# Attention and feed-forward layer on 8 cores: sink products moved behind the first scores, four V spills added ahead of a row sum

## The chip, the cores and the metric

The kernel runs on all 8 NeuronCores of one Trainium2 chip. The batch has 8 sequences, and each core computes one of them alone; nothing passes between cores. The metric is the time on the device, in microseconds, of the slowest core. Times of several runs are given as a median with the lowest and the highest.

## The reference

The input is x with 8 sequences of 2048 rows and 1024 columns. One layer is computed:

```python
q = x @ w_q.T + b_q          # 129 columns
k = x @ w_k.T + b_k          # 129 columns
v = x @ w_v.T + b_v          # 1024 columns
k_full = concat(k_0, k)      # one more key, the sink
v_full = concat(v_0, v)
attn = softmax(q @ k_full.T)
x1 = layernorm(x + (x + attn @ v_full))
ffn = x1 @ W.T + b + x1 @ (up_aux @ (lora_up @ (lora_down @ down_aux))).T
out = layernorm(x1 + ffn)
```

The queries and keys have 129 columns. 128 of them are done by a matrix product; the last one is a separate term, the key's last column times the query's last column. The sink is a key of its own (`k_0`), with one score for each row.

## The kernel before

All order in this kernel is written out by hand: each engine has one list of instructions, and semaphores tie the lists together. TensorE's list is the body of `tensor` in the listing, VectorE's that of `vector`.

The 2048 rows of a core are 16 tiles of 128 rows. V is computed in 32 units, each one tile by 512 columns, of eight products of 128x128 by 128x512. For the later units the first two products are made early on and set aside in SBUF ("spilled"), since their bank is wanted; the unit then makes the remaining six (`vunit`), and a spilled part is added when the unit is done. `vadd(u)` does that on VectorE (L555). Units 18, 19, 24, 25, 30 and 31 go through ScalarE and GpSimd instead (L731, L926).

PSUM has eight banks of 512 columns. Banks 0 to 3 hold the scores of one tile against 2048 keys, banks 4 to 7 the V units, later on `pv` (the weighted sum of V, L459) and `ffn` (L472). The stretch that the change touches starts at about 64 us. TensorE does there, in this order:

- `qk(3)`, which makes the last 512 columns of Q and K in banks 0 and 1. ScalarE copies them to SBUF: Q first (L721, semaphore `a_qk` at 7), K second (L723, `a_qk` at 8);
- `q_columns` (L392), which puts the queries' last column in bank 2; VectorE copies it to QC (L656, `v_qc`);
- `vunit(17)`, six products;
- `sinks()` (L400): 16 products with one column each, the scores of the sink, in bank 7;
- `scores(0)` (L426): four products, banks 0, 1, 2, 3;
- units 18 to 23, `scores(1)`, units 24 to 29, `scores(2)`, units 30 and 31, then `pv(0, 0)`, and in the middle of `pv(0, 1)` `scores(3)`. `scores(j)` with j from 1 on waits until the exponential of tile j-1 has read the banks (`a_exp`, the accumulator read of L742).

Unit 20 is the first to write bank 7 again and waits for `v_sk`, which VectorE gives when it has read the sinks.

For each tile VectorE does `smax(j)`: `skey(j)` (L561, 128x2048) adds the last column's term to the scores, L568 takes the maximum and L572 takes it together with the sink's. ScalarE then does the exponential (L742) and that of the sink (L744), and VectorE's `row_sum(j)` (L578, L581) makes the reciprocal of the sum from both. Ahead of tile 0, VectorE turns the sinks' products and QC into the sink's scores of all 16 tiles (L662, 128x16). `y_half(i, n)` (L588) adds half of a tile of `pv` to the ring buffer, in which GpSimd must have added the sink's part (L914).

In the middle VectorE's list reads:

```python
vadd(17)
ve.wait_ge(v_qc, 1)
ve.wait_ge(t_sink, 1)
...
smax(1)
vadd(26)
vadd(27)
row_sum(1)
vadd(28)
vadd(29)
smax(2)
```

Of the kernel before, what the change touches and what calls it, by code (L numbers as in the profile page):

```python
# [42 lines left out]
def build_nc():  # L43
# [98 lines left out]
    def bank(b, n=1):  # L142
        return PB[:, b * 512:(b + n) * 512]
# [27 lines left out]
    a_qk, a_e2, a_exp, a_ps = (  # L171
        sem(n) for n in ("a_qk", "a_e2", "a_exp", "a_ps"))
# [7 lines left out]
    with nc.Block() as blk:  # L180
# [71 lines left out]
        def _(te):  # L252
# [51 lines left out]
            def vpair(u, p, first):  # L304

                vmm(VU[u], VBANK[u], 2 * p, first, ND - 1)
                ins = vmm(VU[u], VBANK[u], 2 * p + 1, first, ND - 1)
                if p == 3:
                    ins.then_inc(t_v, 1)
# [39 lines left out]
            def v_moved(u):  # L349
                te.wait_ge(a_v if u in VPOOL else v_v, VDONE[u])  # L350

            def vunit(u):
                if u == 16:
                    te.wait_ge(a_qk, 4)
                elif u == 17:
                    te.wait_ge(v_kb, 1)
                elif u == 20:
                    te.wait_ge(v_sk, 1)
                elif u > 20:
                    v_moved(u - 4)  # L360
                for p in range(1, 4):
                    vpair(u, p, 2)
# [26 lines left out]
            def q_columns():  # L389

                for m in range(4):
                    ins = te.matmul(bank(2)[:, 4 * m:4 * m + 4], KE[:, m * 128:(m + 1) * 128],  # L392
                                    PICK[:, 0:4], start=True, stop=True)
                ins.then_inc(t_qc, 1)

            def sinks():

                te.wait_ge(a_qk, 8)
                for j in range(NT):
                    ins = te.matmul(bank(7)[:, j:j + 1], QT[:, j * 128:(j + 1) * 128],  # L400
                                    K0M[:, 0:1], start=True, stop=True)
                ins.then_inc(t_sink, 1)
# [16 lines left out]
            def scores(j):  # L419
                if j == 0:  # L420
                    te.wait_ge(v_qc, 1)
                    v_moved(16)
                else:
                    te.wait_ge(a_exp, j)
                for n in range(4):
                    ins = te.matmul(bank(n), QT[:, j * 128:(j + 1) * 128],  # L426
                                    KT[:, n * 512:(n + 1) * 512], start=True, stop=True)
                ins.then_inc(t_s, 1)
# [16 lines left out]
            def pv(i, n):  # L445
                if n == 0:
                    te.wait_ge(q_pt[i % 2], 16 * (i // 2 + 1))
                if i >= 1:
                    te.wait_ge(v_y, 2 * (i - 1) + n + 1)
                elif n == 0:  # L450
                    v_moved(29)
                    te.wait_ge(g_v, 2)
                else:
                    v_moved(31)
                    te.wait_ge(g_v, 6)
                for c in range(NT):
                    if i == 0 and n == 1 and c == 8:
                        scores(3)
                    ins = te.matmul(bank(4 + n), PT[i % 4][:, c * 128:(c + 1) * 128],  # L459
                                    VH[:, c * D + n * 512:c * D + (n + 1) * 512],  # L460
                                    start=(c == 0), stop=(c == NT - 1))
                ins.then_inc(t_pv, 1)
# [43 lines left out]
            qk(3)  # L506
            q_columns()
            vunit(17)
            sinks()
            scores(0)  # L510
            for u in range(18, 24):
                vunit(u)
            scores(1)
            for u in range(24, 30):
                vunit(u)
# [17 lines left out]
        def _(ve):  # L533
# [15 lines left out]
            def vadd(u):  # L549

                t, n = VU[u]
                s = VSPILL.index(VU[u])
                ve.wait_ge(t_v, u + 1)
                ve.wait_ge(v_sp if s % 2 else a_sp, s // 2 + 1)
                ve.tensor_tensor(VH[:, t * D + n * 512:t * D + (n + 1) * 512], bank(VBANK[u]),  # L555
                                 SPL[SLOT[s]][:, :], OP.add).then_inc(v_v, 1)

            def skey(j):
                ve.wait_ge(t_s, j + 1)

                ve.scalar_tensor_tensor(bank(0, 4), KB[:, :], QC[:, j:j + 1], bank(0, 4),  # L561
                                        OP.mult, OP.add)
                ve.drain()

            def smax(j):
                if j != 3:
                    skey(j)
                ve.reduce_max(M2[:, 2 * j:2 * j + 1], bank(0, 4), axis=AX)  # L568
                ve.drain()
                if j == 0:  # L570
                    ve.wait_ge(v_sk, 1)
                ve.tensor_reduce(NM[:, j:j + 1], M2[:, 2 * j:2 * j + 2], axis=AX, op=OP.max,  # L572
                                 negate=True).then_inc(v_nm, 1)

            def row_sum(j):

                ve.wait_ge(a_ps, j + 1)
                ve.tensor_scalar(LS[:, j:j + 1], LACC[:, j:j + 1], PS[:, j:j + 1], 2.0,  # L578
                                 OP.add, OP.mult)
                ve.drain()  # L580
                ve.reciprocal(RLH[:, j:j + 1], LS[:, j:j + 1]).then_inc(v_rl, 1)  # L581
# [64 lines left out]
            for u in range(8, 16):  # L646
# [9 lines left out]
            ve.tensor_copy(QC[:, :].rearrange("p (n m) -> p m n", n=4),  # L656
                           bank(2)[:, 0:16].rearrange("p (m n) -> p m n", m=4)).then_inc(v_qc, 1)
            vadd(17)
            ve.wait_ge(v_qc, 1)
            ve.wait_ge(t_sink, 1)  # L660
            ve.wait_ge(q_bcol, 16)
            ve.scalar_tensor_tensor(M2[:, :].rearrange("p (j k) -> p j k", k=2)[:, :, 1],  # L662
                                    QC[:, :], BCOL[:, 3:4], bank(7)[:, 0:16],
                                    OP.mult, OP.add).then_inc(v_sk, 1)
            smax(0)
            vadd(20)
            vadd(21)
            row_sum(0)
            vadd(22)
            vadd(23)  # L670
            smax(1)
            vadd(26)
            vadd(27)
            row_sum(1)
            vadd(28)
            vadd(29)
            smax(2)
            y_half(0, 0)
            row_sum(2)
# [369 lines left out]
```

## Time and profile before

| what | us |
|---|---|
| median of 3 runs | 273.14 |
| lowest, highest | 272.85, 273.67 |
| the profiled execution's own time | 273.51 |
| span of its slowest core (core 7), first to last instruction | 271.0 |
| spans of the 8 cores | 269.7 to 271.0 |
| TensorE busy | 261.4 (96%) |
| VectorE busy | 169.5 (63%) |
| ScalarE busy | 157.9 (58%) |
| GpSimd busy | 190.0 (70%) |

The span is 2.5 us shorter than the time of that execution, which also holds what lies before the first and behind the last instruction. All rows are of core 7, and times in them are microseconds from the start of its span. TensorE is PE in them and its weight loads PEld, VectorE is DVE, ScalarE ACT and GpSimd POOL. Matmuls overlap: a start is recorded, an end is modelled and lies behind the start of the next one.

### The profile page before, as it was taken

To read this page: it belongs to the slowest core of one execution; us is meant where nothing else is said; L and a number is where in the kernel's file an instruction comes from. 1 tells how busy PE (TensorE), PEld (TensorE's weight loads), DVE (VectorE), ACT (ScalarE), POOL (GpSimd) and SP (SyncE) were. 2 spreads that over 40 slices of the span, in tenths; PEclk is the share of its full clock that TensorE was granted. 3 is DMA by queue.
4 is the path that set the end of the run, shared out by engine and by line. 5 is a ranking of instruction groups with operands and counts; after the bars stand their busy time and mean duration, and the time that the engine had idled before them with its cause. 6 is when DMAs were issued, how large, how long until landed. Compare 5 with 4: busy or idle time off the path is not lost.

```text
span 271.0 us, 4317 instructions; the slowest of 8 cores (269.7 to 271.0 us)
## 1 busy us (share of the span) xinstructions
PE 261.4 (96%) x1270; PEld 117.8 (43%) x1270; DVE 169.5 (63%) x296; ACT 157.9 (58%) x269; POOL 190.0 (70%) x134
## 2 busy tenths in 40 slices
PE   7899999999999999999999999999999999999991
PEld 2344444334444444444444444444444444444460
DVE  0470427335888688297785877868768687622454
ACT  1570000761424347388888777787777878774672
POOL 7980000275893706999999999989797797978551
PEclk9999999999999999999999999999999999999998
DMA  6999999799979735835598576495975936441145
GB/s 132 160 166 168 168 149 174 193 210 191 137 93 310 208 94 102 110 62 155 134 179 217 155 164 195 95 225 145 165 189 106 215 116 116 122 111 44 37 143 207
DMA packets 61270, 41.06 MB, mean 152 GB/s; under 512 B 52010, under 2 KB 52266, under 8 KB 61248
## 3 DMA queue, kind: packets, MB, share of 16 engines
q1 hardware_dynamic: 55504, 30.81, 49.9%
q0 software_dynamic: 5600, 9.86, 23.7%
q8 instruction: 10, 0.16, 0.2%
q10 hardware_dynamic: 144, 0.13, 0.1%
q14 instruction: 12, 0.10, 0.1%
HBM read 28.62 MB, written 8.39 MB: 137 GB/s over the span
## 4 chain that ended last, share of the span: by engine, by line
PE 90%; DVE 3%; DMA 3%; ACT 1%; issue 1%; DVEq 1%; SPq 0%; ACTq 0%
PE PB L459 39%; PE PB L290 20%; PE PB L472 19%; PE PB L426 5%; PE PB L280 3%; DMA stg<-wvP 3%; PE PB L282 3%; DVE M L568 1%; DVE PB L561 1%; ACT p L742 1%; PE PB L370 1%; PE PB L440 1%; DVE ST L628 0%; DVEq L627 0%; DVE ring L625 0%
## 5 line engine op out<-in xcount | busy, mean ns | idle before, releaser
L459 PE MATMUL PB<-VH,pt 128*128 128x512 bf16 x512 | 113.0, 379 | 0.0
L459 PEld LDWEIGHTS PB<-VH,pt 128*128 128x128 bf16 x512 | 50.0, 98 | 60.5 <-issue 0.3
L290 PE MATMUL PB<-WV,XT 128*128 128x512 bf16 x256 | 56.2, 379 | 1.2 <-DVE WV L641 1.2
L472 PE MATMUL PB<-WEFF,x1t 128*128 128x512 bf16 x240 | 53.9, 379 | 0.0
L742 ACT ACTIVATE p<-PB,NM 128x2048 bf16<-128x2048 f32 x16 | 31.4, 1964 | 17.0 <-DVE NM L572 17.0
L588 DVE SCALAR_TENSOR_TENSOR ring<-PB,RLH,ring 128x512 f32<-128x512 f32 x32 | 23.8, 750 | 27.9 <-PE PB L459 16.5
L914 POOL TENSOR_TENSOR ring<-ring,VT 128x1024 f32<-128x1024 f32 x16 | 37.6, 2353 | 3.3 <-POOL VT L910 3.1
L934 POOL TENSOR_TENSOR ring<-ring,BB 128x1024 f32<-128x1024 f32 x16 | 37.7, 2354 | 2.4
L290 PEld LDWEIGHTS PB<-WV,XT 128*128 128x128 bf16 x256 | 24.8, 98 | 31.6 <-issue 2.1
L561 DVE SCALAR_TENSOR_TENSOR PB<-KB,QC,PB 128x2048 f32<-128x2048 bf16 x16 | 37.6, 2347 | 1.1 <-PE PB L426 1.1
L901 POOL TENSOR_TENSOR ring<-ring,BVB 128x1024 f32<-128x1024 f32 x16 | 37.6, 2353 | 0.0
L568 DVE TENSOR_REDUCE M<-PB 128x1 f32<-128x2048 f32 x16 | 36.6, 2290 | 1.2
L472 PEld LDWEIGHTS PB<-WEFF,x1t 128*128 128x128 bf16 x240 | 23.5, 98 | 28.3
L931 POOL TENSOR_SCALAR ring<-ring,R,NM 128x1024 f32<-128x1024 f32 x16 | 19.1, 1194 | 22.8 <-ACT x1b L766 22.8
L751 ACT ACTIVATE x1b<-ring,MN 128x1024 bf16<-128x1024 f32 x16 | 18.4, 1149 | 23.3 <-DVE MN L595 23.3
L608 DVE SCALAR_TENSOR_TENSOR ring<-PB,ring 128x512 f32<-128x512 f32 x30 | 20.6, 691 | 17.5 <-PE PB L472 17.5
L897 POOL DMA_DIRECT2D WEFF<-WT x8 | 7.1, 1047 | 34.7 <-ACT WEFF L735 31.9
L766 ACT ACTIVATE x1b<-ring,NM,R 128x1024 bf16<-128x1024 f32 x16 | 19.8, 1240 | 1.7 <-ACT NM L761 0.4
L910 POOL TENSOR_SCALAR VT<-V0B,PS,RLH 128x1024 f32<-128x1024 f32 x16 | 19.1, 1195 | 0.0
L771 ACT ACTIVATE SQ<-ring,MN 128x1024 bf16<-128x1024 f32 x15 | 17.0, 1134 | 1.3 <-DVE MN L615 1.3
L801 ACT ACTIVATE ring<-ring,NM,R 128x1024 f32<-128x1024 f32 (+1 forms) x14 | 16.7, 1195 | 1.3
L555 DVE TENSOR_TENSOR VH<-PB,spl 128x512 bf16<-128x512 f32 x18 | 11.5, 685 | 8.9 <-PE PB L290 8.9
(86 smaller groups left out, 220.8 us busy)
## 6 DMA issues: line engine op xcount, KB each, us to landing
out<-ring SPq DMA_DIRECT2D x15, 512.0 KB, 2.9
ring<-x SPq DMA_DIRECT2D x14, 512.0 KB, 5.3
XT<-xP POOLq DMA_DIRECT2D x15, 256.0 KB, 24.2
WEFF<-WT POOLq DMA_DIRECT2D x8, 256.0 KB, 13.8
WV<-wvP POOLq DMA_DIRECT2D x7, 256.0 KB, 17.8
ring<-x POOLq DMA_DIRECT2D x2, 512.0 KB, 36.2
WQK<-wqkP POOLq DMA_DIRECT2D x2, 288.0 KB, 28.1
stg<-xP SPq DMA_DIRECT2D x1, 512.0 KB, 5.9
```

The costliest lines, as they stand in the source:

```text
L290: return te.matmul(bank(b), XT[:, o:o + 128], WV[:, (n * ND + c) * 512:(n * ND + c + 1) * 512], start=(c == first), stop=(c == last))
L459: ins = te.matmul(bank(4 + n), PT[i % 4][:, c * 128:(c + 1) * 128], VH[:, c * D + n * 512:c * D + (n + 1) * 512], start=(c == 0), stop=(c ...
L472: ins = te.matmul(bank(6 + n), X1T[i % 4][:, c * 128:(c + 1) * 128], WEFF[:, c * D + n * 512:c * D + (n + 1) * 512], start=(c == 0), stop= ...
L561: ve.scalar_tensor_tensor(bank(0, 4), KB[:, :], QC[:, j:j + 1], bank(0, 4), OP.mult, OP.add)
L568: ve.reduce_max(M2[:, 2 * j:2 * j + 1], bank(0, 4), axis=AX)
L588: ve.scalar_tensor_tensor(RING[i % NS][:, sl], bank(4 + n), RLH[:, i:i + 1], RING[i % NS][:, sl], OP.mult, OP.add, accum_out=SY[:, 2 * i + ...
L608: ve.scalar_tensor_tensor(RING[i % NS][:, sl], bank(6 + n), 1.0, RING[i % NS][:, sl], OP.mult, OP.add, accum_out=SZ[:, 2 * i + n:2 * i + n ...
L742: ac.activation(P[j % 2][:, :], bank(0, 4), AF.Exp, bias=NM[:, j:j + 1], scale=1.0, accum_out=LACC[:, j:j + 1]).then_inc(a_exp, 1)
L766: ac.activation(X1B[i % 2][:, :], RING[i % NS][:, :], AF.Identity, bias=NM1[:, i:i + 1], scale=R1[:, i:i + 1]).then_inc(a_x1b, 1)
L901: g.tensor_tensor(RING[i % NS][:, :], RING[i % NS][:, :], BVB[:, :], OP.add).then_inc(g_xb, 1)
L914: g.tensor_tensor(RING[i % NS][:, :], RING[i % NS][:, :], VT[:, :], OP.add).then_inc(g_xs, 1)
L934: g.tensor_tensor(RING[i % NS][:, :], RING[i % NS][:, :], BB[:, :], OP.add).then_inc(g_yb, 1)
```

## The change

`sinks()` is called behind `scores(0)` in place of ahead of it, and its wait for `a_qk` at 8 goes. `scores` goes through the banks in the order 2, 0, 1, 3, for every tile; for tile 0 it waits for `a_qk` at 7 ahead of bank 0, and at 8 ahead of bank 1. On VectorE, `skey(0)` is done ahead of the small operation on the sinks, and no longer in `smax(0)`. `vadd(28)` and `vadd(29)` are done ahead of `row_sum(1)`.

```diff
@@ -395,7 +395,6 @@
             def sinks():
 
-                te.wait_ge(a_qk, 8)
                 for j in range(NT):
                     ins = te.matmul(bank(7)[:, j:j + 1], QT[:, j * 128:(j + 1) * 128],
                                     K0M[:, 0:1], start=True, stop=True)
@@ -422,7 +421,9 @@
                     v_moved(16)
                 else:
                     te.wait_ge(a_exp, j)
-                for n in range(4):
+                for n in (2, 0, 1, 3):
+                    if j == 0 and n < 2:
+                        te.wait_ge(a_qk, 7 + n)
                     ins = te.matmul(bank(n), QT[:, j * 128:(j + 1) * 128],
                                     KT[:, n * 512:(n + 1) * 512], start=True, stop=True)
                 ins.then_inc(t_s, 1)
@@ -506,8 +507,8 @@
             q_columns()
             vunit(17)
+            scores(0)
             sinks()
-            scores(0)
             for u in range(18, 24):
                 vunit(u)
             scores(1)
@@ -563,7 +564,7 @@
             def smax(j):
-                if j != 3:
+                if j not in (0, 3):
                     skey(j)
                 ve.reduce_max(M2[:, 2 * j:2 * j + 1], bank(0, 4), axis=AX)
                 ve.drain()
@@ -656,6 +657,7 @@
             vadd(17)
+            skey(0)
             ve.wait_ge(v_qc, 1)
             ve.wait_ge(t_sink, 1)
             ve.wait_ge(q_bcol, 16)
@@ -669,11 +671,9 @@
             vadd(22)
             vadd(23)
             smax(1)
-            vadd(26)
-            vadd(27)
+            for u in range(26, 30):
+                vadd(u)
             row_sum(1)
-            vadd(28)
-            vadd(29)
             smax(2)
             y_half(0, 0)
             row_sum(2)
```

TensorE's list around the first scores, before (L400 are the sinks, L426 the scores, L290 the V products, L392 the queries' last column):

```order
L392 MATMUL PB<-PICK,KE 128x4 x4
L290 MATMUL PB<-WV,XT 128x512 x6
L400 MATMUL PB<-K0M,QT 128x1 x16
L426 MATMUL PB<-KT,QT 128x512 x4
L290 MATMUL PB<-WV,XT 128x512 x36
```

The same place with the change, where some lines have moved by one in the file (L399 are the sinks, L427 the scores):

```order
L392 MATMUL PB<-PICK,KE 128x4 x4
L290 MATMUL PB<-WV,XT 128x512 x6
L427 MATMUL PB<-KT,QT 128x512 x4
L399 MATMUL PB<-K0M,QT 128x1 x16
L290 MATMUL PB<-WV,XT 128x512 x36
```

The 16 sinks and the four scores have changed places; nothing else moves on TensorE.

VectorE's list from spill 17 to the key term of tile 2, before (L555 is `vadd`, L662 the operation on the sinks, L561 `skey`, L568 and L572 the maximum, L578 and L581 `row_sum`):

```order
L555 TENSOR_TENSOR VH<-PB,spl_83 128x512
L662 SCALAR_TENSOR_TENSOR M_118<-QC,BCOL,PB 128x16
L561 SCALAR_TENSOR_TENSOR PB<-KB,QC,PB 128x2048
L568 TENSOR_REDUCE M_118<-PB 128x1
...
L555 TENSOR_TENSOR VH<-PB,spl_92 128x512
L555 TENSOR_TENSOR VH<-PB,spl_93 128x512
L578 TENSOR_SCALAR LS<-LACC,PS 128x1
L581 RECIPROCAL RLH<-LS 128x1
L555 TENSOR_TENSOR VH<-PB,spl_94 128x512
L555 TENSOR_TENSOR VH<-PB,spl_95 128x512
L561 SCALAR_TENSOR_TENSOR PB<-KB,QC,PB 128x2048
```

The same with the change (all these lines are one further down, the operation on the sinks is L664):

```order
L556 TENSOR_TENSOR VH<-PB,spl_83 128x512
L562 SCALAR_TENSOR_TENSOR PB<-KB,QC,PB 128x2048
L664 SCALAR_TENSOR_TENSOR M_118<-QC,BCOL,PB 128x16
L569 TENSOR_REDUCE M_118<-PB 128x1
...
L556 TENSOR_TENSOR VH<-PB,spl_92 128x512
L556 TENSOR_TENSOR VH<-PB,spl_93 128x512
L556 TENSOR_TENSOR VH<-PB,spl_94 128x512
L556 TENSOR_TENSOR VH<-PB,spl_95 128x512
L579 TENSOR_SCALAR LS<-LACC,PS 128x1
L582 RECIPROCAL RLH<-LS 128x1
L562 SCALAR_TENSOR_TENSOR PB<-KB,QC,PB 128x2048
```

The key term of tile 0 now stands ahead of the operation on the sinks, and both operations of tile 1's row sum behind four spills (26 to 29) in place of two. ScalarE, GpSimd and the DMA queues do the same in the same order.

## Rows read from the trace of the kernel before

**Rows 1.** Busy time of each engine from 115 to 262 us.
```profile
core 7: us, PE busy (x) PEld busy (x) DVE busy (x) ACT busy (x) POOL busy (x), PEclk, DMA share, GB/s
115.00:262.00 147.00, 147.00 (x686) 66.87 (x684) 101.34 (x198) 112.97 (x199) 128.18 (x69) 1.00 0.62 142
```

**Rows 2.** Timeline of TensorE's products: start, duration, line, [idle before <-releaser].
```profile
64.48 1.46 PE L290 MATMUL PB<-WV,XT 128*128 128x512 bf16 x6
66.05 0.54 PE L400 MATMUL PB<-K0M,QT 128*128 128x1 bf16 x16
66.45 1.02 PE L426 MATMUL PB<-KT,QT 128*128 128x512 bf16 x4
67.31 7.93 PE L290 MATMUL PB<-WV,XT 128*128 128x512 bf16 x36
75.08 1.03 PE L426 MATMUL PB<-KT,QT 128*128 128x512 bf16 x4
...
83.95 1.02 PE L426 MATMUL PB<-KT,QT 128*128 128x512 bf16 x4
...
87.40 5.34 PE L459 MATMUL PB<-VH,pt 128*128 128x512 bf16 x24
93.05 1.02 PE L426 MATMUL PB<-KT,QT 128*128 128x512 bf16 x4 [0.31 <-ACT p L742]
93.91 2.32 PE L459 MATMUL PB<-VH,pt 128*128 128x512 bf16 x10
```

**Rows 3.** Timeline of ScalarE: last K copy, accumulator reads of tiles 0 to 2.
```profile
65.22 0.68 ACT L723 ACTIVATE KT<-PB,BCOL 128x512 bf16<-128x512 f32 x1
...
74.57 0.19 ACT L742 ACTIVATION_READ_ACCUMULATOR p<-PB,NM 128x1 f32 x1
...
83.61 0.19 ACT L742 ACTIVATION_READ_ACCUMULATOR p<-PB,NM 128x1 f32 x1
...
92.71 0.19 ACT L742 ACTIVATION_READ_ACCUMULATOR p<-PB,NM 128x1 f32 x1
```

**Rows 4.** Timeline of TensorE's weight loads.
```profile
83.92 0.56 PEld L426 LDWEIGHTS PB<-KT,QT 128*128 128x128 bf16 x4 [0.54 <-issue]
...
114.59 0.35 PEld L459 LDWEIGHTS PB<-VH,pt 128*128 128x128 bf16 x3 [0.30 <-issue]
```

**Rows 5.** Timeline of VectorE.
```profile
66.11 0.69 DVE L555 TENSOR_TENSOR VH<-PB,spl 128x512 bf16<-128x512 f32 x1 [1.20 <-PE PB L290]
66.77 0.23 DVE L662 SCALAR_TENSOR_TENSOR M<-QC,BCOL,PB 128x16 f32<-128x16 f32 x1
67.58 2.35 DVE L561 SCALAR_TENSOR_TENSOR PB<-KB,QC,PB 128x2048 f32<-128x2048 bf16 x1 [0.58 <-PE PB L426]
70.02 2.29 DVE L568 TENSOR_REDUCE M<-PB 128x1 f32<-128x2048 f32 x1
...
75.05 0.21 DVE L578 TENSOR_SCALAR LS<-LACC,PS 128x1 f32<-128x1 f32 x1 [1.13 <-ACT PS L744]
...
76.71 2.34 DVE L561 SCALAR_TENSOR_TENSOR PB<-KB,QC,PB 128x2048 f32<-128x2048 bf16 x1
...
81.67 1.29 DVE L555 TENSOR_TENSOR VH<-PB,spl 128x512 bf16<-128x512 f32 x2
84.09 0.21 DVE L578 TENSOR_SCALAR LS<-LACC,PS 128x1 f32<-128x1 f32 x1 [1.14 <-ACT PS L744]
...
84.55 1.29 DVE L555 TENSOR_TENSOR VH<-PB,spl 128x512 bf16<-128x512 f32 x2
85.75 2.34 DVE L561 SCALAR_TENSOR_TENSOR PB<-KB,QC,PB 128x2048 f32<-128x2048 bf16 x1
...
113.72 0.75 DVE L588 SCALAR_TENSOR_TENSOR ring<-PB,RLH,ring 128x512 f32<-128x512 f32 x1 [4.71 <-POOL ring L914]
```

**Rows 6.** Timeline of GpSimd.
```profile
89.70 1.19 POOL L910 TENSOR_SCALAR VT<-V0B,PS,RLH 128x1024 f32<-128x1024 f32 x1
...
103.89 1.20 POOL L931 TENSOR_SCALAR ring<-ring,R,NM 128x1024 f32<-128x1024 f32 x1 [10.43 <-ACT x1b L766]
```

## The prediction

> **What bounds the kernel now.** I read the busy time of a late stretch first. From 115 to 262 us TensorE is busy for all 147.00 us, VectorE for 101.34, ScalarE for 112.97 and GpSimd for 128.18 [rows 1]. The granted clock is 1.00 there, the higher of its two levels, 2.4 GHz. So whatever TensorE loses before that stretch is lost at the end, and whatever it gets back early is won at the end, as long as nobody else holds it up later.
>
> Next the starts on TensorE from 64 to 96 us [rows 2]. In the run of 36 V products from 67.31 to 75.08 us one product with 512 columns takes 7.77 / 36 = 0.2158 us, start to start. With that step I work out when each next group could have begun, and what it lost:
> - six products from 64.48: next due 65.77, the sinks start at 66.05. Lost 0.28.
> - 40 products from 75.08: next due 83.71, `scores(2)` starts at 83.95. Lost 0.24.
> - 24 products from 87.40: next due 92.58, `scores(3)` starts at 93.05. Lost 0.47.
>
> The other joints there lose nothing (75.08 is due when it starts, and 93.91 is 0.86, four steps, behind 93.05). The three gaps are 0.99 us, all that can be had between 64 and 96 us. (A printed end is modelled, so the idle time in a row is smaller than these.)
>
> Then who ends each gap. ScalarE's copy of the last K block ends at 65.22 + 0.68 = 65.90, and the sinks' first product starts 0.15 later [rows 2, 3]. The accumulator reads of the exponentials end at 83.80 and 92.90 [rows 3]; `scores(2)` and `scores(3)` start 0.15 later both times. The weight load of `scores(2)` had been idle for 0.54 us and starts with the release, at 83.92 [rows 4]. So the first gap is a copy, the two others are exponentials that come late.
>
> They come late because of VectorE [rows 5]. From the start of a tile's key term (`skey`) to its maximum are 2.44 us (67.58 to 70.02); and ahead of the key terms of tiles 1 and 2 stand V spills and a row sum that waits for ScalarE (at 75.05 for 1.13 us, at 84.09 for 1.14).
>
> **The change, step by step.**
>
> *1. Scores ahead of the sinks, bank by bank.* The product for bank 2 needs the 16 columns that VectorE has copied long before, so it starts at 65.77. Bank 0 needs the copy of the last Q block, which ends before that of K; it starts at 65.99. Bank 1 needs the K copy of 65.90, so not before 66.05, and it is due at 66.20: no gap. The last score starts at 66.42 in place of 66.45 + 0.65 = 67.10, 0.68 earlier. The 16 sinks take 0.40 us as now (66.05 to 66.45 [rows 2]) and hide behind nothing: they are on TensorE's path before and after. V unit 18 starts at 66.42 + 0.22 + 0.40 = 67.04 in place of 67.31: all of the first 0.27 to 0.28.
>
> *2. VectorE's side of it.* It now starts `skey(0)` 0.48 behind the last score, as it does now (67.10 to 67.58): at 66.90. Spill 17, from 66.11, lets the next one start at 66.77, so it isn't in the way. Then comes the small operation on the sinks, which stood in a gap before and is now between `skey(0)` and the maximum. It starts at 66.90 + 2.44 = 69.34 and takes 0.23 at most [rows 5], about 0.15 start to start if it overlaps as the spills do (0.66 from 0.69). The maximum starts at 69.49 to 69.57, I take 69.53, in place of 70.02. From here on tile 0 is about 0.49 earlier on VectorE and ScalarE (bounds 0.45 and 0.53).
>
> *3. The new wait.* V unit 20 writes the sinks' bank and waits for that small operation. It ends at 69.57; by the 0.15 above unit 20 can start at 69.72. It is due at 67.04 + 12 x 0.2158 = 69.63. Given back: 0.09 (from 0 to 0.15). Behind it in TensorE's queue stand units 21 to 23 and `scores(1)`, which needs the exponential that now ends at 74.76 and 0.49 earlier then; it starts 0.18 earlier, by TensorE alone.
>
> *4. The second gap.* The row sum of tile 0 waits for ScalarE and moves with it by 0.49, and so does `skey(1)`, to 76.22; the scores of tile 1 are there at 76.03 (75.08 - 0.18, three steps for the last of them, 0.48). The exponential of tile 1 ends at 83.80 - 0.49 = 83.31, which allows `scores(2)` at 83.46. TensorE is there at 83.71 - 0.18 = 83.53. The gap closes: gained so far 0.18 + 0.24 = 0.42.
>
> *5. Four spills in a row.* VectorE starts spill 26 at 81.67 - 0.49 = 81.18. Two spills take 1.29 together, each 0.69, so the second starts 0.60 behind the first: spill 27 lets go at 82.38. The last product of unit 29 starts one step ahead of `scores(2)`, at 83.31, and can be read 0.48 later. So spill 28 starts at 82.50 (a unit, 1.29, before), spill 29 at 83.80, and it lets go at 84.40. The row sum costs the 0.46 from 84.09 to 84.55, and `skey(2)` starts at 84.87 in place of 85.75: 0.88 earlier. Without the new order the row sum would stand at 83.60, the two spills end at 85.26 and `skey(2)` be only 0.49 earlier. What the spills push back is the row sum of tile 1, 84.55 to 84.87. GpSimd uses it at 89.70 [rows 6], so 4.8 us of delay would be hidden.
>
> *6. The third gap.* The exponential of tile 2 ends at 92.90 - 0.88 = 92.02, which allows `scores(3)` at 92.17. TensorE is due at 92.58 - 0.42 = 92.16. It starts at 92.17, **0.88 us** earlier than now; 0.11 of the 0.99 is left, nearly all of it at unit 20.
>
> *7. From there on.* The next place with no room is `pv(3, 0)`: `y_half(2, 0)` ends at 114.47, and the weight load starts only at 114.59 after 0.30 idle [rows 4, 5]. VectorE waited 4.71 us there for GpSimd, and GpSimd ahead of that 10.43 us for ScalarE's `x1b(0)` [rows 5, 6]. `x1b(0)` comes behind the exponential of tile 3, and that behind `scores(3)`. So the chain starts at the very product that moves by 0.88, and keeps step with TensorE. Behind 115 us TensorE is never idle [rows 1], so the gain reaches the end whole. The order of the banks in the later scores (2, 0, 1, 3) costs nothing: the same four products, one signal behind the last. DMA queues, ScalarE's and GpSimd's order are as before.
>
> Sum against the profiled execution: 273.51 - 0.88 = 272.6 us. That execution is 0.37 above the median of the three runs, and a difference carries over to them: 273.14 - 0.88 = **272.3 us**, or 0.32% less. A measurement of this kernel can tell about 0.3% from no change, which is 0.82 us. So the forecast lies hardly past that line, and even the full 0.99 us would be 0.36%.
>
> **The rivals.**
> - *Part of it only.* If waits between single banks keep weight loads back, the first gap stays, and if the small operation takes its full 0.23 and more, unit 20 waits longer. By step 6 exponential and TensorE bind alike; a first term of 0 in place of 0.18 puts TensorE at 92.34 and spill 29 0.18 later, `scores(3)` at 92.35: 0.70 gained, 272.4. With only 0.49 for `skey(2)` as well it is 0.40 to 0.49, 272.7. For it: rows 4, where loads stay idle until the release. Against it: every release but one comes before its product is due.
> - *Given back later.* If GpSimd's chain to `y_half(2, 0)` does not move, `pv(3, 0)` stays at 114.6 and returns all: 273.1. For it: the place has no slack today. Against it: GpSimd waits 10.43 us for the moved chain before it [rows 6].
> - *VectorE gets longer than what it hides (slower).* Place: the four spills ahead of the row sum. `skey(2)` stays at 85.75 only if they take (85.75 - 0.46 - 81.18) / 4 = 1.03 us each; beyond that `scores(3)` comes later than now. Two in a row take 1.29 us with the second 0.60 behind the first [rows 5], against it. At 1.1 each it would be 4 x 0.07 = 0.3 us late, 273.4; at a pair's 1.29 each, the bound, 1.04 late and 274.2. The Trainium skill's page "VectorE: DVE Perf Modes", section "The DRAIN you can't avoid", has a pipeline flush of about the operation's duration less 266 ns after every operation before the next starts; for 0.69 us that makes 1.11 us and would make this rival true. By that rule, the trace does not agree: 0.60 from start to start.
>
> **How the numbers follow.** Steps 1 to 7 as they stand, with 0.7 to 0.99 us won: 0.80. Part of it: 0.10. Given back: 0.05. Slower: 0.05. Of the first case somewhat over six in ten should show as over 0.3%, since its centre is 0.88 against a line at 0.82, and medians of such runs differ by a few tenths: 0.50 faster. The rest of it, the second and the third make 0.44 within 0.3%; slower 0.06, with a little for scatter. Range: below, 0.99 won and the 0.29 by which the lowest run lies under the median, 271.9, put at 271.8; above, nothing won with a little scatter, 273.2.
>
> **What would show it.** Right: `scores(0)` starts next to the last product of unit 17 and the sinks follow; unit 20 starts 0.1 late with its weight load idle before; the maximum of tile 0 2.6 us behind the start of `skey(0)`; no gap ahead of `scores(2)`; 0.05 or less ahead of `scores(3)`; the four spills with waits for units 28 and 29 between them; a step from `scores(3)` to `pv(3, 0)` unchanged at 21.6 us. Wrong: a gap of over 0.2 at unit 20 or inside the first scores, `skey(2)` less than 0.7 earlier, or any new gap behind 96 us.

## The result, and the profile after

The changed kernel takes 272.36 us (median of 22 runs) against 273.17 of the kernel before (22 runs). The ratio is 0.9966 with a 95% interval of 0.9955 to 0.9976, so it is faster by 0.24 to 0.45%. One execution of the change, at 312.01 us, was in the chip's slow state, and all ratios and spans here leave such executions out. The medians differ by 0.81 us, and the ratio would make 0.93.

The trace says it more finely. The rows of after are of core 3, on which unit 17 starts at 64.41; on core 7 before it was 64.48. This start varies from core to core, from 62.87 to 64.48 us before and from 63.02 to 64.41 after. So in what follows I measure from the start of unit 17, and write such times with a plus: before, `scores(3)` stands at +28.57 (93.05 - 64.48), on all eight cores at +28.57 to +28.59. After, it stands at +27.90 (92.31 - 64.41), on all eight at +27.89 or +27.90. The change wins **0.67 us** there. The spans of the other executions say the same: the mean span of all eight cores is 270.26 us over 54 executions of the kernel before (those taken with the experiments) and 269.59 over 21 of the change, 0.67 apart with a 95% interval of 0.61 to 0.72.

TensorE's products after (columns as in [rows 2]; lines are one further down, L399 are the sinks, L427 the scores):

```profile
64.41 1.46 PE L290 MATMUL PB<-WV,XT 128*128 128x512 bf16 x6
65.70 1.03 PE L427 MATMUL PB<-KT,QT 128*128 128x512 bf16 x4
66.56 0.54 PE L399 MATMUL PB<-K0M,QT 128*128 128x1 bf16 x16
66.97 8.23 PE L290 MATMUL PB<-WV,XT 128*128 128x512 bf16 x36
75.04 1.03 PE L427 MATMUL PB<-KT,QT 128*128 128x512 bf16 x4
75.90 7.93 PE L290 MATMUL PB<-WV,XT 128*128 128x512 bf16 x36
83.67 1.03 PE L427 MATMUL PB<-KT,QT 128*128 128x512 bf16 x4
...
87.12 5.34 PE L460 MATMUL PB<-VH,pt 128*128 128x512 bf16 x24
92.31 1.02 PE L427 MATMUL PB<-KT,QT 128*128 128x512 bf16 x4
```

The scores start at once behind unit 17 (64.41 + 6 x 0.2158 = 65.70). `scores(2)` is due at 75.04 + 40 x 0.2158 = 83.67 and starts then; `scores(3)` is due at 92.30 (87.12 + 24 x 0.2158) and starts at 92.31. All three old gaps are gone, 0.99 us. But the 36 products from 66.97 to 75.04 take 8.07 us where they took 7.77 [rows 2]: a new gap of 0.30, inside the group. The row of the weight loads shows its place, behind 12 products (units 18 and 19), so at unit 20:

```profile
66.94 2.28 PEld L290 LDWEIGHTS PB<-WV,XT 128*128 128x128 bf16 x12
69.83 4.88 PEld L290 LDWEIGHTS PB<-WV,XT 128*128 128x128 bf16 x24 [0.61 <-issue]
...
113.85 4.24 PEld L460 LDWEIGHTS PB<-VH,pt 128*128 128x128 bf16 x21 [0.29 <-issue]
```

And the chain that ended last, in order of time, shows what unit 20 waited for (DVEq is VectorE's sequencer; L560 to L564 belong to `skey`, L661 to L663 are three waits):

```profile
66.84 2.35 DVE PB L562
69.20 0.04 DVEq L564
69.23 0.05 issue
69.28 0.02 DVEq L661
69.30 0.05 issue
69.35 0.02 DVEq L662
69.37 0.05 issue
69.42 0.02 DVEq L663
69.44 0.04 issue
69.48 0.24 DVE M L664
69.73 0.14 issue
```

`skey(0)` runs, its drain ends, and only then does the sequencer go through the three waits, 0.07 us each, before the operation on the sinks can start: 2.64 behind `skey(0)`'s start. In front of the maximum in [rows 5], where there is a drain and no wait, it was 2.44. VectorE after, to be set beside [rows 5]:

```profile
66.84 2.35 DVE L562 SCALAR_TENSOR_TENSOR PB<-KB,QC,PB 128x2048 f32<-128x2048 bf16 x1
69.48 0.23 DVE L664 SCALAR_TENSOR_TENSOR M<-QC,BCOL,PB 128x16 f32<-128x16 f32 x1 [0.29 <-issue]
69.63 2.28 DVE L569 TENSOR_REDUCE M<-PB 128x1 f32<-128x2048 f32 x1
...
76.32 2.35 DVE L562 SCALAR_TENSOR_TENSOR PB<-KB,QC,PB 128x2048 f32<-128x2048 bf16 x1
...
81.28 2.12 DVE L556 TENSOR_TENSOR VH<-PB,spl 128x512 bf16<-128x512 f32 x3
84.01 0.69 DVE L556 TENSOR_TENSOR VH<-PB,spl 128x512 bf16<-128x512 f32 x1 [0.60 <-PE PB L290]
84.62 0.20 DVE L579 TENSOR_SCALAR LS<-LACC,PS 128x1 f32<-128x1 f32 x1
...
85.00 2.35 DVE L562 SCALAR_TENSOR_TENSOR PB<-KB,QC,PB 128x2048 f32<-128x2048 bf16 x1
```

The key term of tile 2 starts at +20.59 where it started at +21.27 (85.75 - 64.48): 0.68 earlier. In front of it spill 29 waits 0.60 us for unit 29. The exponential of tile 2 follows from it, and its accumulator read ends at 92.16, which with the 0.15 us seen before allows `scores(3)` at 92.31:

```profile
91.97 0.19 ACT L742 ACTIVATION_READ_ACCUMULATOR p<-PB,NM 128x1 f32 x1
```

Later, TensorE is busy for every microsecond again, as in [rows 1] (the number ahead of the last two is the granted clock):

```profile
45.00:65.00 20.00, 19.94 (x138) 7.89 (x136) 9.25 (x10) 10.24 (x14) 10.17 (x10) 1.00 1.00 209
65.00:96.00 31.00, 30.85 (x158) 13.98 (x157) 24.55 (x29) 11.14 (x17) 21.22 (x13) 1.00 0.93 190
...
115.00:261.00 146.00, 146.00 (x680) 66.32 (x679) 100.55 (x194) 112.87 (x199) 127.17 (x69) 1.00 0.61 141
```

### The profile page after: what moved, and what is told of

The parts are those of the page before. It is cut to its first block, busy times and chain, and to the rows that moved or that the text cites. A ratio compares the mean times of both kernels' runs of the same rounds, so it can differ in the third digit from the quotient of the medians.

```text
span 270.2 us, 4318 instructions; the slowest of 8 cores (268.9 to 270.2 us)
## 1 busy us (share of the span) xinstructions
PE 260.1 (96%) x1270; PEld 117.6 (44%) x1270; DVE 169.6 (63%) x296; ACT 157.9 (58%) x269; POOL 189.9 (70%) x134
## 4 chain that ended last, share of the span: by engine, by line
PE 92%; DMA 3%; DVE 2%; issue 1%; ACT 1%; DVEq 0%; SPq 0%; ACTq 0%
PE PB L460 41%; PE PB L290 20%; PE PB L473 19%; PE PB L427 5%; PE PB L280 3%; DMA stg<-wvP 3%; PE PB L282 3%; DVE PB L562 1%; PE PB L370 1%; PE PB L441 1%; DVE ST L629 0%; DVEq L628 0%; DVE ring L626 0%; DVE ring L609 0%; DVE WV L642 0%
## 5 line engine op out<-in xcount | busy, mean ns | idle before, releaser
L290 PE MATMUL PB<-WV,XT 128*128 128x512 bf16 x256 | 56.4, 379 | 2.3 <-DVE WV L642 2.1
L290 PEld LDWEIGHTS PB<-WV,XT 128*128 128x128 bf16 x256 | 24.7, 98 | 32.7 <-issue 3.6
```

The lines of the kernel that those rows point to most:

```text
L290: return te.matmul(bank(b), XT[:, o:o + 128], WV[:, (n * ND + c) * 512:(n * ND + c + 1) * 512], start=(c == first), stop=(c == last))
```

## The experiments

My theory after the result was: each of the three parts closes its gap, and the waits behind the drain cost 0.21 at unit 20. Each kernel was traced; +sc3 below is the distance from unit 17's start to that of `scores(3)`, which is the same to 0.02 us on all eight cores of every kernel.

The column "spans" has by how much the mean span of the eight cores, over the executions of each, is below that of the kernel before (95% intervals of about 0.1 us to either side or less).

| kernel | +sc3, us | below before | spans | ratio to before (95% interval) |
|---|---|---|---|---|
| before | 28.57 | | | 1 |
| the change | 27.90 | 0.67 | 0.67 | 0.9966 (0.9955 to 0.9976) |
| e1: without the spills' order | 28.25 | 0.32 | 0.30 | 0.9980 (0.9966 to 0.9995) |
| e2: the spills' order alone | 28.10 | 0.47 | 0.38 | 0.9987 (0.9973 to 1.0002) |
| e3: two waits ahead of `skey(0)` | 27.75 | 0.82 | 0.77 | 0.9957 (0.9940 to 0.9973) |
| e4: drain behind the operation | 27.60 | 0.97 | 0.96 | 0.9970 (0.9955 to 0.9984) |
| e5: `skey(0)` not moved | 28.03 | 0.54 | 0.47 | 0.9973 (0.9955 to 0.9991) |
| e6: banks in order, one wait | 28.17 | 0.40 | 0.39 | 0.9993 (0.9980 to 1.0006) |
| e7: three more waits | 28.10 | 0.47 | 0.22 | 0.9981 (0.9965 to 0.9998) |

The intervals of the times are wider than the differences between these kernels. What follows therefore rests on the traces. The spans agree with them to 0.1 us, except for e7, whose executions are 0.25 us longer than its +sc3 says. In its traced execution the part behind `scores(3)` is 178.18 us on the mean of the cores, against 177.97 to 178.06 in the others; why is not known.

**e1, the change without its last part.**

```diff
-            for u in range(26, 30):
-                vadd(u)
+            vadd(26)
+            vadd(27)
             row_sum(1)
+            vadd(28)
+            vadd(29)
```

> The change without its last part: row_sum(1) stands again between spills 27 and 28. I measure on the trace from the start of V unit 17's products to the start of scores(3): 28.57 us before, 27.90 after. My theory (the four spills in a row carry half of the gain, since spill 29 waits for unit 29 and only the row sum can be hidden in front of it): tile 2's key term comes 0.32 earlier than before instead of 0.68, and scores(3) starts behind it with a gap, at 28.25; time 0.32 us below before (ratio 0.9988). Rival (the first scores carry all, the spills' order is free): 27.90 and ratio 0.9966.

```profile
64.22 1.46 PE L290 MATMUL PB<-WV,XT 128*128 128x512 bf16 x6
...
92.47 1.02 PE L427 MATMUL PB<-KT,QT 128*128 128x512 bf16 x4 [0.20 <-ACT p L744]
```

92.47 - 64.22 = 28.25, as my theory had it; the rival's 27.90 is out. Moving the scores and their key term wins 0.32 when it stands alone, and the gap ahead of `scores(3)` stays.

**e2, the spills' order alone.** The kernel before, with

```diff
-            vadd(26)
-            vadd(27)
+            for u in range(26, 30):
+                vadd(u)
             row_sum(1)
-            vadd(28)
-            vadd(29)
```

> The kernel before with its spills 26 to 29 in a row ahead of row_sum(1), nothing else. My theory: the gaps ahead of the sinks (0.28) and scores(2) (0.24) stay, the one ahead of scores(3) (0.47) closes, since tile 2's key term starts about 0.67 earlier; from unit 17 to scores(3) 28.10 us, time 0.47 us below before (ratio 0.9983). Rival (the parts only work together): skey(2) waits for the scores that come late, and 28.4 or more remains.

```profile
64.72 1.45 PE L290 MATMUL PB<-WV,XT 128*128 128x512 bf16 x6
...
84.19 1.02 PE L426 MATMUL PB<-KT,QT 128*128 128x512 bf16 x4
...
92.82 1.03 PE L426 MATMUL PB<-KT,QT 128*128 128x512 bf16 x4
```

92.82 - 64.72 = 28.10. `scores(2)` keeps its gap (84.19 - 64.72 = 19.47, the same as 83.95 - 64.48 before), and the third gap is closed. This small edit on VectorE alone wins 0.47, more than the whole first part; the two together win 0.67, less than their sum of 0.79. In e1 `scores(3)` waits for the chain over VectorE, which is 0.32 earlier, and the gap at unit 20 is not felt there. In the change it goes by TensorE, which is only 0.21 earlier at `scores(2)` (+19.26 against +19.47), and 0.21 and the spills' 0.47 make the 0.67 up to rounding.

**e3, two of the three waits ahead of `skey(0)`.**

```diff
-            skey(0)
             ve.wait_ge(v_qc, 1)
-            ve.wait_ge(t_sink, 1)
             ve.wait_ge(q_bcol, 16)
+            skey(0)
+            ve.wait_ge(t_sink, 1)
```

> The change, with two of the three waits between skey(0) and the operation on the sinks (for v_qc and q_bcol, both long met) moved ahead of skey(0). My theory (each wait costs VectorE's sequencer 0.07 us there, since the drain keeps it from running them earlier): the operation starts 0.14 earlier, 2.50 us behind skey(0)'s start instead of 2.64, unit 20 waits 0.16 instead of 0.30, unit 17 to scores(3) is 27.76; ratio 0.9961. Rival (the 0.29 of idle is a lag of the drain or of the sinks' signal): 2.64, 0.30 and 27.90 as in the change.

```profile
66.90 2.35 DVE L562 SCALAR_TENSOR_TENSOR PB<-KB,QC,PB 128x2048 f32<-128x2048 bf16 x1
69.40 0.23 DVE L664 SCALAR_TENSOR_TENSOR M<-QC,BCOL,PB 128x16 f32<-128x16 f32 x1
```

2.50 from start to start, and the 36 products behind the sinks take 7.92 us: a gap of 0.15 to 0.16 in place of 0.30. `scores(3)` is at +27.75.

**e4, the drain behind the operation on the sinks.** That operation reads the sinks' bank and the columns, nothing that `skey(0)` writes; the maximum behind it needs the drain.

```diff
-            skey(0)
+            skey(0, False)
             ve.wait_ge(v_qc, 1)
             ve.wait_ge(t_sink, 1)
             ve.wait_ge(q_bcol, 16)
...
                                     OP.mult, OP.add).then_inc(v_sk, 1)
+            ve.drain()
```

Here `skey(j, drain=True)` leaves out its own drain where it is told to.

> The change, with the drain between skey(0) and the operation on the sinks moved behind that operation, ahead of the maximum that needs it. My theory: the three waits are run while skey(0) is at work, the operation starts about 2.32 us behind skey(0)'s start, unit 20 does not wait any more, and tile 2's key term follows unit 29 by 0.27 earlier; from unit 17 to scores(3) 27.63 us, 0.94 below before (ratio 0.9956), which is all but 0.05 of the three gaps. Rival (another wait takes the place of that at unit 20, ahead of scores(2) or scores(3)): 27.8 or more.

```profile
66.44 2.36 DVE L562 SCALAR_TENSOR_TENSOR PB<-KB,QC,PB 128x2048 f32<-128x2048 bf16 x1
68.71 0.23 DVE L665 SCALAR_TENSOR_TENSOR M<-QC,BCOL,PB 128x16 f32<-128x16 f32 x1
69.04 2.29 DVE L570 TENSOR_REDUCE M<-PB 128x1 f32<-128x2048 f32 x1
```

```profile
64.01 1.45 PE L290 MATMUL PB<-WV,XT 128*128 128x512 bf16 x6
...
66.57 7.93 PE L290 MATMUL PB<-WV,XT 128*128 128x512 bf16 x36
74.33 1.03 PE L427 MATMUL PB<-KT,QT 128*128 128x512 bf16 x4
...
91.61 1.03 PE L427 MATMUL PB<-KT,QT 128*128 128x512 bf16 x4
```

The operation starts 2.27 behind `skey(0)`, before that one ends, with the same three waits in between. The 36 products take 7.76: no gap. `scores(3)` is at +27.60, 0.97 of the 0.99 us. By the trace this is the best of these kernels, 0.30 below the change. The times can't tell it from the change (0.9970 against 0.9966, each within the other's interval), but the mean spans can: 269.30 against 269.59, 0.29 apart (0.20 to 0.38).

**e5, `skey(0)` left behind the operation on the sinks.** Its call ahead of the waits goes, and `smax` has its old test `if j != 3` again.

> The change, with skey(0) left where it was before, behind the operation on the sinks (TensorE still does the scores first, VectorE's spills are still in a row). My theory: the operation waits for the sinks, starts about 2.79 us behind unit 17's start and lets go long before unit 20 is due, so no gap there and scores(1) at 10.33 instead of 10.63; but skey(0) starts 0.6 later than in the change, tile 1's exponential ends late, scores(2) has a gap of about 0.35 and starts at 19.31 (19.26 in the change), scores(3) at 27.94. So moving skey(0) is worth nothing (27.94 against 27.90): it buys at scores(2) what it pays at unit 20. Rival (skey(0) ahead is what makes the first part pay): 28.3 or more.

```profile
64.55 1.46 PE L290 MATMUL PB<-WV,XT 128*128 128x512 bf16 x6
...
74.89 1.02 PE L427 MATMUL PB<-KT,QT 128*128 128x512 bf16 x4
75.75 7.93 PE L290 MATMUL PB<-WV,XT 128*128 128x512 bf16 x36
83.94 1.02 PE L427 MATMUL PB<-KT,QT 128*128 128x512 bf16 x4 [0.26 <-ACT p L741]
```

No gap at unit 20 (`scores(1)` at +10.34), one of 0.42 at `scores(2)` (+19.39, due at +18.97), and `scores(3)` at +28.03. I had said 19.31 and 27.94, and "worth nothing": that is wrong by 0.09, since the operation on the sinks, which waits for their signal, starts at +2.88 and not at +2.79. Both sentences on record miss: moving `skey(0)` is worth 0.13 as the change has it, far from the rival's 0.4 as well. With the drain of e4 it is worth 0.43 (28.03 - 27.60).

**e6, banks in order and one wait.**

```diff
-                for n in (2, 0, 1, 3):
-                    if j == 0 and n < 2:
-                        te.wait_ge(a_qk, 7 + n)
+                if j == 0:
+                    te.wait_ge(a_qk, 8)
+                for n in range(4):
```

> The change, with the first scores in the order of banks 0 to 3 and one wait, for the last K copy, ahead of all four. My theory: the gap of 0.28 stands as before, now ahead of the scores (they start at 1.57), the sinks follow, unit 20 waits its 0.29 for an operation that comes 0.34 later, scores(1) at 10.90, scores(2) at 19.53 without a gap, scores(3) at 28.16: 0.26 of the change's gain is the order of the banks. Rival (the later parts absorb it, since exponentials set scores(2) and scores(3)): 27.95 or less.

```profile
64.89 1.46 PE L290 MATMUL PB<-WV,XT 128*128 128x512 bf16 x6
66.45 1.02 PE L427 MATMUL PB<-KT,QT 128*128 128x512 bf16 x4
...
67.72 8.24 PE L290 MATMUL PB<-WV,XT 128*128 128x512 bf16 x36
75.79 1.03 PE L427 MATMUL PB<-KT,QT 128*128 128x512 bf16 x4
```

The scores start at +1.56, unit 20 is held as in the change (8.07 us for the 36 products), `scores(1)` is at +10.90, and `scores(3)` at +28.17. Nothing later absorbs the 0.27. This edit takes back two things at once, the order of the banks and the waits for each bank by itself, so the 0.27 belongs to both together, and not to the order as the recorded text has it. My estimate, from rows: with waits for each bank and the order 0 to 3, bank 1 would be due at +1.29 + 0.22 = +1.51, and the K copy allows it at +1.57 (65.90 + 0.15 - 64.48, [rows 2, 3]). So the order would be worth 0.06, and the waits for each bank most of the 0.27. No run has one without the other.

**e7, three more waits.** Behind the three waits, `ve.wait_ge(q_bcol, 16)` three times more.

> The change, with three more waits, all long met, between skey(0) and the operation on the sinks. My theory (0.07 us for each wait there, and TensorE passes the delay on): the operation starts 2.85 us behind skey(0), unit 20 waits 0.51, scores(1) at 10.84, scores(3) at 28.11. Rival (the sequencer's waits are free, the 0.29 idle is something else): 2.64, 0.30, 27.90.

```profile
67.04 2.75 PE L290 MATMUL PB<-WV,XT 128*128 128x512 bf16 x12
70.14 5.34 PE L290 MATMUL PB<-WV,XT 128*128 128x512 bf16 x24 [0.35 <-DVE M L666]
```

The operation starts 2.85 behind `skey(0)` (66.91 to 69.76), unit 20 waits 70.14 - 67.04 - 2.59 = 0.51, and `scores(3)` is at +28.10 on average. Three waits cost 0.21 on VectorE and 0.20 at the end of the stretch, so 0.07 each, passed on whole by TensorE up to `scores(3)`.

## Why the prediction was right, and where it was not

The direction, the three gaps and their causes hold, and the interval of the measured ratio contains the forecast 0.32%. The sum was 0.88 and the trace has 0.67. The main case had asked for 0.7 to 0.99, so the trace lies just outside it, and two of the signs named for being wrong are there: a gap over 0.2 at unit 20 (0.30), and `skey(2)` less than 0.7 earlier (0.68). That the time came out at 272.36 against the forecast 272.3 is luck: with 0.67 in place of 0.88 the same working gives 272.5.

- *Step 1, first scores.* Right to the hundredth: scores at once behind unit 17, sinks next, unit 18 0.27 earlier (+2.56 against +2.83). e6 shows that waits for each bank and the order of the banks carry it together, by the estimate above mostly the waits.
- *Step 2, VectorE's side.* `skey(0)` starts at +2.43, forecast +2.42. **This step then failed:** the operation on the sinks was put 2.44 behind it, the distance of the maximum in [rows 5], and it is 2.64. The three waits in front of it were costed at nothing. The maximum follows 2.79 behind `skey(0)`, forecast 2.63, and tile 0 is 0.32 earlier, outside the bounds of 0.45 to 0.53.
- *Step 3, unit 20.* Its wait was named with the right place and sized at 0.09, from 0 to 0.15; it is 0.30, the difference being the 0.20 of step 2 and the 0.01 of `skey(0)`'s start. The text had called over 0.2 at this place a sign of being wrong, and it is: this is the mis-sized term. e3, e4 and e7 move it to 0.15, 0 and 0.51.
- *Step 4.* `scores(2)` starts when TensorE is there, as forecast, though 0.21 rather than 0.42 earlier than before.
- *Step 5, four spills.* The mechanism is right: the row sum stands behind spill 29, which waits for unit 29. The key term is 0.68 earlier, not 0.88, for TensorE was 0.21 late. Two smaller errors cancel here by luck: spill 29 starts 0.56 behind the last product of unit 29 and not 0.48 (83.67 - 0.22 to 84.01), and the row sum costs 0.38 behind it and not 0.46 (84.62 to 85.00). e1 against the change puts the new order at 0.35 (forecast 0.39), and e2 shows that it wins 0.47 with nothing else changed.
- *Step 6.* TensorE and the exponential meet within 0.01, at 92.30 and 92.31. Of the 0.99, 0.32 is left, 0.30 of it at unit 20; forecast 0.11.
- *Step 7.* Right: from `scores(3)` to the weight load of `pv(3, 0)` are 21.54 us before (93.05 to 114.59) and after (92.31 to 113.85). From `scores(3)` to the end of a core's span are 177.9 to 178.3 us in both and in all seven experiments.

Of the rivals, "given back later" is excluded by step 7, "VectorE gets longer" by the rows of the spills: spill 29 waits for TensorE for 0.60 us and 0.61 later the row sum starts. In that rival, the estimate of 1.11 us for each spill takes the flush alone out of the Trainium skill's page "VectorE: DVE Perf Modes", section "The DRAIN you can't avoid". The same section adds that a next operation that is not held starts earlier. The trace agrees with that addition: 0.61 us from spill 29 (0.69 long) to the row sum, so the estimate was never the price here. "Part of it only", which had a chance of 0.10, came nearest with its 0.70 us: unit 20 does wait longer, as it says, though not for the reasons given. Waits between single banks held nothing back, and the small operation did not last longer, it started later.

The times read 0.81 to 0.93 where trace and spans have 0.67. A time is that of the slowest core, and the start of unit 17 lies anywhere from 62.7 to 64.9 us over the cores of the nine traced kernels, three times the effect. The span of the slowest core alone, over the same 54 and 21 executions, is 0.75 lower on average. 0.67 / 273.17 is a ratio of 0.9975, inside the interval, so nothing more than scatter is needed for the rest; that it is scatter is not shown.

## What to carry to other kernels

When TensorE is the bound, list its gaps by due times first, since they cap the gain: here 0.99 us. In these traces waits that were long met cost VectorE nothing without a drain (e4), and 0.07 us each behind one (e3, e7): put waits ahead of the operation that is drained, or put the drain as late as its first reader allows. Where an operation has to wait for another engine and work behind it does not, do that work first: VectorE waited 1.14 us for ScalarE with two adds behind the row sum, and those two adds moved ahead of it won 0.47 of the 0.99 us (e2).

## What the runs showed of the hardware

- A wait between two VectorE operations costs 0.07 us behind an explicit drain (0.02 in the sequencer and 0.05 to the next one): 2.44, 2.50, 2.64 and 2.85 us from a key term to the next operation with no, one, three and six waits. Without the drain three waits cost nothing: 2.27 us, and the operation starts before the one ahead ends. The Trainium skill's page "VectorE: DVE Perf Modes", section "The DRAIN you can't avoid", says of copies with and without a semaphore after each: "the semaphore costs nothing extra here". By that sentence, the trace of e4 agrees; behind an explicit drain the measurements of e3 and e7 decide, 0.07 us for each wait.
- From the start of the operation that gives the signal to TensorE's next product are 0.38 us (69.48 to 69.86 in the change, 69.76 to 70.14 in e7), 0.14 of them behind its end (the 0.14 from 69.73 in the change's chain).
- The granted clock was 1.00, the 2.4 GHz level, in the three stretches of the change shown above. A TensorE gap of 0.30 us stands in the second of them.
